# Cross attention with a routed feed-forward: late expert tiles anchored at each expert's last row, and a new order of the last tile, of the projection and of the scaling

**Profile.** How to read it: one execution, slowest core, us unless ns; L and a number is a source line. 1 busy time by engine, 2 the same in 40 slices (tenths; PEclk the granted TensorE clock), 3 DMA queues, 4 the chain that set the end, 5 groups by cost and what they waited for, 6 DMA issues and landing times.

```text
span 432.7 us, 14509 instructions
## 1 busy us (share of the span) xinstructions
PE 389.3 (90%) x6016; PEld 322.5 (75%) x6016; DVE 274.7 (63%) x731; ACT 245.1 (57%) x516; POOL 237.3 (55%) x243
## 2 busy tenths in 40 slices
PE   8989999989999999999999999999988887179990
PEld 4667878878887788788888877888877776068870
DVE  3485676568657775876586668657787678325440
ACT  5647656665666566666666665666655553125550
POOL 4432226837683767486655837582415428756563
PEclk9999999999999999999999999999999999679996
DMA  8900101011110111011111001002404301565210
GB/s 266 334 28 26 35 19 50 27 52 52 51 52 26 53 50 52 26 62 41 52 63 38 11 19 53 2 27 83 164 11 118 78 9 64 175 157 156 81 33 6
DMA packets 23647, 29.21 MB, mean 67 GB/s; under 512 B 2803, under 2 KB 17653, under 8 KB 23456
## 3 DMA queue, kind: packets, MB, share of 16 engines
q1 hardware_dynamic: 19648, 21.00, 16.0%
q0 software_dynamic: 2832, 6.50, 4.4%
q10 hardware_dynamic: 1104, 0.79, 0.6%
HBM read 18.63 MB, written 10.11 MB: 66 GB/s over the span
## 4 chain that ended last, share of the span: by engine, by line
PE 78%; DVE 7%; ACT 5%; issue 3%; DMA 2%; POOL 2%; ACTq 1%; SPq 0%; POOLq 0%
PE bank L628 20%; PE bank L695 13%; PE bank L636 11%; PE bank L682 7%; PE bank L646 6%; PE bank L661 6%; PE bank L873 6%; PE bank L854 4%; PE bank L862 2%; PE bank L711 1%; ACT turned L993 1%; DVE x_lo L1206 1%; DVE total L1188 1%; POOL soft L519 1%; PE bank L703 1%
## 5 line engine op out<-in xcount | busy, mean ns | idle before, releaser
L514 POOL TENSOR_TENSOR soft<-soft,inv 128x1024 f32<-128x1024 f32 x28 | 53.3, 1903 | 77.1 <-DVE inv L1189 77.1
L980 ACT COPY qk<-bank 128x512 f32<-128x512 f32 x104 | 60.4, 583 | 33.0 <-PE bank L628 30.6
L695 PEld LDWEIGHTS bank<-wo_sb,attended 128*128 128x128 f32 x512 | 66.5, 191 | 7.8 <-ACT attended L998 2.0
L695 PE MATMUL bank<-wo_sb,attended 128*128 128x128 f32 x512 | 67.7, 275 | 1.6 <-ACT attended L998 1.6
L636 PE MATMUL bank<-rounded 128*128 128x512 f32 x192 | 61.9, 425 | 5.7 <-ACT dot L1003 1.6
L998 ACT COPY attended<-bank 128x512 f32<-128x512 f32 x64 | 34.4, 589 | 55.9 <-PE bank L682 55.9
L1182 DVE TENSOR_REDUCE top<-bank 128x8 f32<-128x512 f32 x64 | 43.8, 685 | 32.9 <-PE bank L646 32.8
L628 PE MATMUL bank<-rounded,parts 128*128 128x512 f32 x192 | 58.0, 416 | 1.5 <-ACT qk L980 1.2
L628 PE MATMUL bank<-x_hi,parts 128*128 128x512 f32 x128 | 53.2, 424 | 0.2 <-ACT qk L980 0.2
L586 POOL DMA_INDIRECT out<-qk x39 | 38.1, 976 | 21.4 <-DVE qk L1396 13.0
L1188 DVE TENSOR_REDUCE total<-soft 128x16 f32<-128x1024 f32 x32 | 38.9, 1215 | 17.0 <-ACT soft L989 16.9
(11 more groups left out here) (154 smaller groups left out, 667.0 us busy)
## 6 DMA issues: line engine op xcount, KB each, us to landing
qk<-sorted_rows SPq DMA_DIRECT2D x39, 130.0 KB, 2.1
ctxT<-ctx_t SPq DMA_DIRECT2D x8, 256.0 KB, 2.7
upw<-up_w SPq DMA_DIRECT2D x1, 2048.0 KB, 12.6
up_high<-fxT SPq DMA_DIRECT2D x8, 256.0 KB, 3.1
parts<-up_high SPq DMA_DIRECT2D x1, 2048.0 KB, 8.9
xin<-x SPq DMA_DIRECT2D x7, 256.0 KB, 2.9
xres<-x SPq DMA_DIRECT2D x7, 256.0 KB, 2.9
out<-qk POOLq DMA_INDIRECT x39, 2.3
```

The source lines that it names most:

```text
L514: nc.gpsimd.tensor_tensor(rows_of, rows_of, inv[:, b2].unsqueeze(2).to_broadcast([P, HEADS, SEQ]), ALU.mult).then_inc(normed, 1)
L695: last = mm(Y_BANK[:, 0:D], attended[:, b2, j, :], wo_sb[:, j, :], start=(j == 0), stop=(j == PAIRS - 1), skip_group_check=True)
L980: copy(qk[:, par, u, :], bank[:]).then_inc(unit_act_out, 1)
```

**Old kernel.**

| | before |
|---|---|
| time, median of 3 | 436.03 us (434.82 to 437.34) |
| profiled execution: its own time / its span | 434.56 us / 432.7 us |
| TensorE (matmul) busy | 389.3 us (90%) |
| VectorE, ScalarE, GpSimd busy | 274.7, 245.1, 237.3 us |
| TensorE idle ahead of the first late tile | 10.9 us |
| span from 40 to 310 us, TensorE busy in it | 270 us, 263.0 us |

**Computes.**

```python
x = x + attention(layernorm(x), ctx, Wq, Wk, Wv, Wo)   # |i-j| <= 128 always holds for 64 rows: no mask
x = x + ffn(layernorm(x))

def ffn(x):                                  # x: [4096, 128]
    xn  = x * scale * rsqrt(mean(x**2) + 1e-6)
    ids = argmin(|xn|**2 + |c|**2 - 2 * xn @ c.T)      # 8 centroids
    for e in range(8):
        a, g = split(xn @ up_w[e])           # 128 -> 2 x 256
        y = (a * silu(g)) @ down_w[e]        # 256 -> 128
        out = where(ids == e, y, out)
    return out + x
```

**Change tried.** The late tiles are now cut so that the last one of each expert ends at its last row; where the first late tile of an expert then begins ahead of its own part, it computes rows again that an early tile had, and GpSimd waits, ahead of the late stores, until the 16 early ones have landed. So no padding is written behind the experts; 128 rows ahead of each region are filled once, ahead of time. The counts come out of the matmuls that rank the last group. Ranks and places of the last two groups come one pair earlier, and GpSimd issues both of their scatters ahead of all stores. The last tile's attention stands ahead of the second pair. In every step of a group the second half of the projection comes after the last unit, and waits for ScalarE's copies are passed inside the next product. The scale is put on the transposed rows as ScalarE copies them, so the transposes need one product less ahead of them. In the last group the order of VectorE changes, and GpSimd normalises whole tiles, but for the last.

```diff
@@ -32,7 +32,8 @@
...
 ID_AT = 2 * D
-REGION = TOKENS + P
+REGION = P + TOKENS
...
     ctxt_v = ctx_t.rearrange("d (g n) -> g d n", g=GROUPS)
-    table = nc.dram_tensor("sorted_rows", (EXPERTS * REGION + P, ROW), F32)
+    table = nc.dram_tensor("sorted_rows", ((EXPERTS + 1) * REGION, ROW), F32)
     up_high = nc.dram_tensor("up_high", (P, EXPERTS * 2 * HID), F32)
...
+            sp.wait_ge(consts_made, 2)
+            sp.dma_start(table.ap().rearrange("(e r) c -> r e c", r=REGION)[0:P],
+                         pad_row[:].unsqueeze(1).to_broadcast([P, EXPERTS + 1, ROW])).then_inc(guarded, 16)
...
@@ -395,18 +401,15 @@
...
-            sp.wait_ge(pads_found, 1)
-            for e in range(EXPERTS // 2):
-                row = sp.value_load(pad_i[0:1, e:e + 1], min_val=0, max_val=EXPERTS * REGION - P)
-                sp.dma_start(table[bass.ds(row, P), :], pad_row[:]).then_inc(padded, 16)
             sp.wait_ge(tiles_found, 4)
-            sp.wait_ge(padded, 16 * EXPERTS)
-            sp.wait_ge(scattered, 16 * (TILES + 1))
+            sp.wait_ge(guarded, 16)
+            sp.wait_ge(scattered, 16 * TILES)
...
+            def rooted(g, par):
+                pool.wait_ge(xl_done, g + 1)
+                if g > 0:
+                    pool.wait_ge(scattered, 16 * TPG * g)
+                nc.gpsimd.tensor_tensor(rows[:, par, :, D:2 * D], xl[:], per_row(root2[:, 1, :]),
+                                        ALU.mult).then_inc(xn_done, 1)
             def scaled(g, par):
-                pool.wait_ge(xl_done, g + 1)
-                pool.wait_ge(small_in, 32)
-                pool.wait_ge(scattered, 16 * (TPG * g + 1))
-                to = rows[:, par, :, 0:D]
-                nc.gpsimd.tensor_tensor(to, xl[:], per_row(root2[:, 1, :]), ALU.mult).then_inc(rows_rooted, 1)
-                pool.wait_ge(rows_rooted, g + 1)
-                nc.gpsimd.tensor_tensor(to, to, scale_b[:].unsqueeze(1).to_broadcast([P, TPG, D]),
-                                        ALU.mult).then_inc(xn_done, 1)
+                pool.wait_ge(xn_done, g + 1)
+                pool.wait_ge(small_in, 48)
+                nc.gpsimd.tensor_tensor(rows[:, par, :, 0:D], rows[:, par, :, D:2 * D],
+                                        scale_b[:].unsqueeze(1).to_broadcast([P, TPG, D]),
+                                        ALU.mult).then_inc(rows_done, 1)
...
-            pool.dma_start(table[EXPERTS * REGION:, :], pad_row[:]).then_inc(scattered, 16)
...
                 pool.wait_ge(inv_found, s + 1)
-                rows_of = soft[:, b2].rearrange("p j b k -> p (j b) k")
-                if s < TILES - TPG:
-                    nc.gpsimd.tensor_tensor(rows_of, rows_of, inv[:, b2].unsqueeze(2).to_broadcast([P, HEADS, SEQ]),
-                                            ALU.mult).then_inc(normed, 1)
-                else:
-                    even = rows_of[:, 0:PAIRS]
-                    nc.gpsimd.tensor_tensor(even, even, inv[:, b2, 0:PAIRS].unsqueeze(2).to_broadcast([P, PAIRS, SEQ]),
-                                            ALU.mult).then_inc(normed, 1)
+                n = HEADS if s < TILES - 1 else PAIRS
+                rows_of = soft[:, b2].rearrange("p j b k -> p (j b) k")[:, 0:n]
+                nc.gpsimd.tensor_tensor(rows_of, rows_of, inv[:, b2, 0:n].unsqueeze(2).to_broadcast([P, n, SEQ]),
+                                        ALU.mult).then_inc(normed, 1)
...
             def scatter(g, par):
                 pool.wait_ge(place_done, g + 1)
-                pool.wait_ge(xn_done, g + 1)
-                pool.wait_ge(base_done, 3 * (g + 1) + 1)
-                settle_p(1)
+                pool.wait_ge(rows_done, g + 1)
+                if g < GROUPS - 1:
+                    pool.wait_ge(base_done, 3 * (g + 1) + 1)
+                else:
+                    pool.wait_ge(base_done, 3 * g + 2)
+                    pool.wait_ge(last_base_done, 1)
+                settle_p(1 + g // (GROUPS - 1))
...
             root_x2(last - 1)
             normalise(s + 3, 1)
             norm_x2(last - 1, 1 - par)
+            rooted(last - 1, 1 - par)
             scaled(last - 1, 1 - par)
-            residual(last - 1, 1 - par)
+            nc.gpsimd.tensor_copy(rows[:, 1 - par, :, ID_AT:ID_AT + 1].bitcast(U32),
+                                  token_f[:].unsqueeze(2)).then_inc(base_done, 1)
+            pool.wait_ge(base_done, 3 * last - 1)
+            settle_p(0)
+            nc.gpsimd.tensor_scalar(token_f[:], token_f[:], float(GT), None, ALU.add).then_inc(base_done, 1)
+            pool.wait_ge(rows_done, last)
+            pool.wait_ge(xnT_ready, last)
+            nc.gpsimd.tensor_tensor(rows[:, 1 - par, :, D:2 * D], x2[:, 1 - par], xl[:], ALU.add).then_inc(base_done, 1)
+            pool.wait_ge(base_done, 3 * last + 1)
+            nc.gpsimd.tensor_copy(rows[:, par, :, ID_AT:ID_AT + 1].bitcast(U32),
+                                  token_f[:].unsqueeze(2)).then_inc(base_done, 1)
...
             def store(q):
+                if q == EARLY // 2:
+                    for b in range(EARLY):
+                        pool.wait_ge(stored[b], 16)
                 for n in of_pair(q):
                     j = 2 * q + n
...
             root_x2(last)
+            scaled(last, par)
             scatter(last - 1, 1 - par)
-            store(0)
-            residual(last, par)
-            store(1)
             scatter(last, par)
-            for q in range(2, FPAIRS):
+            for q in range(FPAIRS):
                 store(q)
...
-                if half and s >= TILES - TPG:
-                    pe.wait_ge(odd_normed, s - (TILES - TPG) + 1)
+                if half and s == TILES - 1:
+                    pe.wait_ge(odd_normed, 1)
...
-                    last = nc.tensor.transpose(bank[:, t * P:(t + 1) * P], rows[:, par, t, 0:D], ident[:])
+                    last = nc.tensor.transpose(bank[:, t * P:(t + 1) * P], rows[:, par, t, D:2 * D], ident[:])
...
-                mm(to[:, 0:n].rearrange("p (t e) -> p t e", e=EXPERTS), ones_b[:],
-                   seen[:].unsqueeze(1).to_broadcast([P, TPG, EXPERTS]),
-                   start=False, stop=True).then_inc(ranks_ready, 1)
+                last = mm(to[:, 0:n].rearrange("p (t e) -> p t e", e=EXPERTS), ones_b[:],
+                          seen[:].unsqueeze(1).to_broadcast([P, TPG, EXPERTS]), start=False, stop=True)
+                if g == GROUPS - 1:
+                    m = n + EXPERTS
+                    mm(to[:, n:m], ones_b[:], seen[:], start=True, stop=False)
+                    for t in range(TPG):
+                        last = mm(to[:, n:m], ones_b[:], onehot[:, t, :], start=False, stop=(t == TPG - 1))
+                last.then_inc(ranks_ready, 1)
...
-            def after_waits(s, g, t):
+            def after_waits(s, g, t, has_prev=False):
                 if s > 0:
                     attend_waits(s - 1)
                 scores_waits(s + 1, g + (t + 1) // TPG, (t + 1) % TPG)
+                if t == 1 and g < GROUPS - 1:
+                    pe.wait_ge(x_hi_out, g + 2)
+                    pe.wait_ge(x_lo_out, g + 2)
+                if t == 2 and has_prev:
+                    pe.wait_ge(dots_taken, g)
+                if t == 3 and has_prev:
+                    pe.wait_ge(ranks_taken, g)
...
@@ -804,38 +843,33 @@
                     if valued:
                         project(s - 2, t % 2, 0)
                     next_unit(2)
-                    if valued:
-                        project(s - 2, t % 2, 1)
                     if follows:
                         turn_probs(s - 1, (t + 1) % 2, 1)
                     if t == 1:
                         pe.wait_ge(shifted, 2 * s + 1)
                         turn_x(g + 1)
+                    next_values(0)
                     if t == 2 and has_prev:
                         pe.wait_ge(shifted, 2 * s + 1)
                         turn_normed(g - 1, 1 - par, S_BANK[0])
-                    next_values(0)
                     next_unit(3)
+                    if valued:
+                        project(s - 2, t % 2, 1)
                     if t == 2 and has_prev:
                         pe.wait_ge(shifted, 2 * s + 2)
                         dots(g - 1, S_BANK[1])
                     if t == 3 and has_prev:
                         pe.wait_ge(shifted, 2 * s + 1)
                         ranks(g - 1, S_BANK[0])
-                    if t == 1:
-                        pe.wait_ge(x_hi_out, g + 2)
-                        pe.wait_ge(x_lo_out, g + 2)
-                    if t == 2 and has_prev:
-                        pe.wait_ge(dots_taken, g)
-                    if t == 3 and has_prev:
-                        pe.wait_ge(ranks_taken, g)
-                    next_values(1, lambda: after_waits(s, g, t))
+                    next_values(1, lambda: after_waits(s, g, t, has_prev))
                     if follows:
...
@@ -901,48 +937,38 @@
                     context_values(t + 1, par, 1)
```

(212 more changed lines are left out.)

77 lines of the change are left out of this document (35 added, 42 removed).

**Estimate beforehand.** TensorE's path, ending 14 us earlier by the summed gains, and GpSimd's store queue, ending at 413 against 426.5, were taken to tie. So 12 us in all were expected: 424 us, 8 times in 10 between 419 and 430.

**Outcome.** New time over old: 0.9516, so faster.

The changed kernel takes 415.19 us (median of 4, 413.67 to 417.45) beside 436.68 us before (434.82 to 437.88): a ratio of 0.9516, 95% interval 0.9458 to 0.9573, or 21.5 us less. The traced execution has a span of 413.2 us, 19.5 us less than before.

The account below looks back on a forecast made before the run.

Parts of the forecast that it names:

- TensorE is busy 263.0 of 270 us, so reordering there can win little: TensorE from 40 to 310 us: waits for copies are some 3 us, of which 2 us were counted as gained.
- The way to the other side: Groups: projection's later half delays residual adds, each step 0.4 us longer (+11 us), scatters no sooner: 445 us; slower 0.04.
- The last attention group: Probabilities come late behind VectorE's sum and the residual add; three waits and the work ahead of them give 2 to 3 us.
- The hole ahead of the late tiles: TensorE's 10.89 us wait before the late tiles: without padding and with earlier ranks and scatters, 8.5 us go.
- The clock: TensorE's clock after the hole ahead of the late tiles: a shorter hole should let it fall less, 1 us.
- GpSimd's queue of stores: All 39 stores follow the scatters: 49 us plus 2.3 us waiting for early stores, ending at 413 against 426.5 before.

**Why the size was wrong though the direction was right.**

**The main cause.** The medians differ by 21.5 us and the two traced executions by 19.5 us. The 19.5 us are 11.4 us won in the attention groups, 2.7 us in the last attention group, and 6.1 us up to the first late tile, less 0.7 us behind it. In the groups, TensorE's new order puts the projection's second half over ScalarE's copies, and each of four steps is shorter: 38.3 instead of 40.2 us a group. With only TensorE's order in the groups put back the kernel took 435.12 us, as long as before the change, and the groups ended 19.7 us later. Of these, 3.5 us are the waits for ScalarE's copies of x, the distances and the ranks (measured with these put back alone), 3.9 us a wait for the copy of the transposed rows, and some 5 us single long steps whose cause stays open. That leaves some 7 us to the projection's half by subtraction; it was not put back alone.

**The step that failed: "TensorE is busy 263.0 of 270 us, so reordering there can win little".** I counted 2 us and the groups gave 11.4. The busy share was the wrong evidence. Over one group before the change TensorE was busy 39.49 of 40.24 us, and the same matmuls took 38.28 us after it: 1.21 us of the 1.96 us won had been counted as busy. In a step without extra work the product behind ScalarE's copy held the chain for 0.94 us and, with the projection between, for 0.70; the chain showed it and the busy row did not. By the Trainium skill, Perfetto Trace Analysis, section "Tensor Engine Instruction (MATMUL, LD_WEIGHTS)", the end of a TensorE instruction is estimated and not observed. The trace is in keeping with that, though it does not prove it: matmuls that start 0.23 us apart have rows of 0.39 us, and such a row ends 0.02 us after the start of a product that had waited for ScalarE. A listed wait of 0.3 us, six times for the distances, was a trace of what was lost, not its amount: with the waits for x's copies, the distances and the ranks ahead of the product again, the kernel took 419.5 us, 4.3 us more.

**The way to the other side was real.** I had named the danger that the later projection delays the residual add and lengthens every step by 0.4 us, 11 us in all. The move alone, in the kernel before, took 447.94 us against 434.46 beside it, 13.5 us slower, by this delay. But it did not lengthen every step: one of a group's four fell from 9.31 to 9.06 us, and the next two grew from 9.86 and 11.61 to 10.78 and 12.50 us, the second of these behind four products on GpSimd. The move needs other parts of the change. With VectorE's copies of x and of its unit ahead of the add as well it still took 443.29 us (435.86 beside it), since TensorE then waited 1.6 us in each group for GpSimd's scaled rows. With the whole change but the scale ahead of the transposes it took 425.54 us, 10.4 us more than the changed kernel; 6.8 us of that are the step that transposes, which is 1.1 us longer in each of six groups. ScalarE's squares and rounding, which the change moves away from the exponentials, stood in the chain of that kernel too; their order was not run alone. The other way about, the new orders of ScalarE and VectorE with TensorE's old one lost the groups 8.3 us against before: the orders are worth something only together.

**The last attention group: right in size.** I gave it 2 to 3 us and it gave 2.7. VectorE's sum no longer stands behind the residual add, and the steps there fell from between 7.0 and 7.5 us to between 6.3 and 6.4. That this order is the cause is read from the rows; no run put it back alone.

**The hole ahead of the late tiles: right in kind, short in size.** I counted 8.5 us from scatters and padding and 1 us from the clock. The idle stretch fell from 10.89 to 4.25 us, 6.6 us. I had put the scatters into the chain ahead of the padding; the trace before has ScalarE's work for the last early pair there (368.96), then the issue of the padding. The 2.17 us that I took for the first late tile's read are the second tile's, issued 1.1 us after the first. With the cost of padding put back and the scatters early the hole was 10.92 us again and the kernel 7.3 us slower. The old place of the scatters without padding was not run. What the sum missed is what takes over. The last scatter was issued by 350.04 and SyncE's wait for the scatters ended at 352.2, but then SyncE waited for something else, from 355 to 360 us of the changed kernel:

```profile
SPq L399 <- DVE t_experts L1398: 4.5, 1, 4.5
```

VectorE names the late tiles (writes their first rows and experts) only at 356.3 to 356.7, behind its work on the products of the last early pair. SyncE then reads the first row number, and the first late read is issued at 357.49. So the scatters' earlier end was partly not used. VectorE's last sum that the names need had ended by 353.0:

```profile
352.83 0.18 DVE L1387 TENSOR_TENSOR tile_r<-tile_r,late_row 128x24 f32<-128x24 f32 x1
...
356.26 0.25 DVE L1394 TENSOR_SCALAR t_row<-tile_r 128x24 int32<-128x24 f32 x1
```

So it is VectorE's order that held the names back; names ahead of the last pair's work were not run.

**The clock: wrong.** I expected a shorter hole to save 1 us. The granted clock, in the column behind POOL, of the changed kernel:

```profile
360.00:365.00 5.00, 3.75 (x15) 3.24 (x15) 1.01 (x3) 0.52 (x2) 3.78 (x5) 0.50 0.66 186
```

It is 0.50, the 1.2 GHz level, right after 4.25 us without work, as it was 0.55 after 10.89 us before. The first late pair's output product took 2.07 us in both kernels where the pairs that follow take 0.89.

**GpSimd's queue of stores: no loss.** All 39 stores now follow the scatters. I had the queue end 13.5 us earlier than before and TensorE 14 us earlier, and took 12 us because the two tie. So I let the queue cost 2 us, of which the last 1.5 had no row behind them. It did wait 2.30 us for the early stores to land, at 373, and issued its stores 1.29 us apart, but the scatters ended 11.5 us sooner than I had put the start of the queue (350.0, not 361.5), mostly since the groups had won so much. From the late pairs on it waited 0.93 us for VectorE in each pair again, so TensorE's path set the end, as before.

**What to carry to other kernels.**

A row that says TensorE is busy does not say that it cannot go faster: compare the same product's share of the chain at places with and without a copy in front of it (0.94 against 0.70 us here), and put independent work there. Such a move shifts what other engines wait for, so list who consumes the moved result and reorder each queue with it: TensorE's move alone cost 13.5 us, and the others' orders without it lost as much as the rest of the change had won. When one term of a hole goes (padding, 7.3 us), look at once for what ends second; here 4.25 of the 10.89 us stayed, with the names of the tiles on VectorE as the last thing waited for.

**What was not expected of the hardware.**

After 4.25 us without work TensorE's granted clock was 0.50 in the five microseconds that followed, and it fell at the end of the idle stretch (0.95 from 358 to 359 us, 0.50 from 359 to 360), so that the cost came when the work was back. The microsecond in which it rose, in the changed kernel and in the kernel before (the granted clock is the third figure from the end):

```profile
365.00:366.00 1.00, 1.00 (x4) 0.83 (x3) 0.00 (x0) 0.50 (x2) 0.69 (x2) 0.64 0.56 155
...
384.00:385.00 1.00, 1.00 (x6) 0.96 (x5) 0.29 (x1) 0.22 (x1) 0.77 (x1) 0.73 0.39 92
```

So it was back at 1.00 (2.4 GHz) 6.3 us after the first late tile's transpose in the changed kernel (366 less 359.72), and 5.2 us after it before (385 less 379.81). In the chains of waits it is 5.8 us from the first late pair's second transpose to the next pair's first (366.68 less 360.85), against 5.2 us behind the hole of 10.89 us (386.13 less 380.98). The shorter hole was thus followed by a start that was no faster; this is most of the 0.7 us that the late tiles gave back.
